# Constant rows of the key stack written by a DMA instead of a GpSimd memset

### Which function is being tuned?

```python
h = take(embeddings, x) @ project_kernel                 # [8, 256, 256]
h = h + linear_attention(layernorm(h))                   # 32 heads of 8, relu q k v
# masked softmax attention, 16 heads of 16
sim = cosine(q[:, 5:], guide).mean(heads)                # scaled by min and max over all 8 batches
pos = sim > 0.9
l = where(key_mask, q * scale @ k.T, -inf)               # a class of keys for each class of queries
out = softmax(l) @ v
h = h + out @ W_proj + b_proj
```

### What was edited?

The memset of k_st rows 96 to 99 on GpSimd is gone. SyncE issues one more DMA behind its weight loads: it copies ones from two partitions of the bf16 tile `warm` (filled by VectorE as its first instruction) to rows 98 and 99 for all 16 heads, and counts on the semaphore that already collects the parts of the stack. The memsets of the other constants stay, and TensorE waits for four of them instead of five.

```diff
-        NLOAD = 2 * KC * sum(RUNS)
+        NLOAD = 2 * KC * sum(RUNS) + 1
...
             sp.dma_start(b_ffn[:, :], ffn_bias.unsqueeze(0).to_broadcast([P, C])).then_inc(bias_in, 16)
 
+
+            sp.wait_ge(const_dve, 1)
+            sp.dma_start(k_st[ROW_MAX:ROWS, :, :],
+                         warm[0:2, 0:S].unsqueeze(1).to_broadcast([2, FH, S])).then_inc(stack_in, 16)
...
             for i, (dst, value) in enumerate(((q_st[ROW_CLASS:ROW_MAX, :, S:NQ], -1.0),
                                               (q_st[ROW_CLASS:ROW_CLASS + 1, :, S:NQ], 0.0),
-                                              (k_st[ROW_CLASS:ROWS, :, :], 1.0),
                                               (v_st[:, :, :, FD:2 * FD], 1.0),
                                               (v_st[:, :, :, FD + 1:FD + 2], 2.0))):
...
-            pe.wait_ge(st_const, 5)
+            pe.wait_ge(st_const, 4)
```

### What does the profiler show before the change?

The page is one execution under the profiler, slowest core; times in us unless marked ns, Lnnn a source line. Parts: engine busy times, 40 slices in busy tenths (PEclk is TensorE's granted clock), DMA queues, the critical chain, the costliest instruction groups (busy, mean ns, idle before and its releaser), DMA issues.

```text
span 121.0 us, 2569 instructions; the slowest of 8 cores (118.0 to 121.0 us)
## 1 busy us (share of the span) xinstructions
PE 107.2 (89%) x945; PEld 80.7 (67%) x945; DVE 86.8 (72%) x288; ACT 59.0 (49%) x125; POOL 43.6 (36%) x63
## 2 busy tenths in 40 slices
PE   4978919986989988999899999989979999999971
PEld 1543805874879877898799899979764345534540
DVE  4427880437392999999857979898975899937762
ACT  3132222317442696879629857572472013987310
POOL 2788797005870089346806184400000011100000
PEclk9999995899999999999999999999999999999999
DMA  2893985000101000101601344200000000000002
GB/s 52 190 267 81 146 219 156 27 0 3 42 23 27 0 0 3 46 5 40 131 8 31 102 108 100 58 0 0 0 0 5 10 0 1 7 3 0 0 3 87
DMA packets 7398, 5.98 MB, mean 49 GB/s; under 512 B 1021, under 2 KB 6874, under 8 KB 7386
## 3 DMA queue, kind: packets, MB, share of 16 engines
q1 hardware_dynamic: 6600, 4.65, 15.4%
q0 software_dynamic: 512, 1.05, 4.1%
q10 hardware_dynamic: 274, 0.13, 0.4%
HBM read 3.94 MB, written 0.26 MB: 35 GB/s over the span
## 4 chain that ended last, share of the span: by engine, by line
PE 70%; DVE 18%; ACT 5%; issue 4%; POOLq 0%; POOL 0%; DVEq 0%
PE ps L1160 7%; PE ps L1228 7%; PE ps L1152 6%; PE ps L1124 6%; PE ps L1195 6%; PE ps L1167 5%; DVE mx L1040 4%; PE ps L1445 4%; PE ps L1434 3%; DVE eps_sd L791 3%; PE ps L1203 2%; PE ps L1182 2%; PE ps L1320 2%; PE ps L1468 2%; PE ps L1454 2%
## 5 line engine op out<-in xcount | busy, mean ns | idle before, releaser
L333 POOL DMA_INDIRECT emb<-in_embeddings,ids x16 | 15.5, 970 | 5.0 <-issue 2.5
L378 POOL TENSOR_TENSOR gq_part<-gq_part,gq_bias 128x544 f32<-128x544 f32 x6 | 8.3, 1383 | 17.2 <-ACT gq_part L503 16.9
L1124 PE MATMUL ps<-warm 128*128 128x512 bf16 x29 | 10.8, 440 | 1.5 <-DVE warm L669 1.5
L510 ACT ACTIVATE kv<-ps,rs 128x512 f32<-128x512 f32 x16 | 10.4, 684 | 3.2 <-PE ps L1160 2.9
L1040 DVE TENSOR_REDUCE mx<-ps 128x2 f32<-128x512 f32 x16 | 10.2, 683 | 0.6 <-PE ps L1398 0.5
L647 ACT ACTIVATE ex<-ps 128x522 f32<-128x522 f32 x16 | 9.0, 603 | 1.8 <-PE ps L1434 1.7
L1195 PE MATMUL ps<-vk,q_t 128*128 128x144 f32 x64 | 9.1, 286 | 0.0
L1195 PEld LDWEIGHTS ps<-vk,q_t 128*128 128x128 f32 x64 | 8.4, 190 | 0.1
L1160 PE MATMUL ps<-qkv_emb_hi,emb_t_hi 128*128 128x512 f32 x16 | 7.0, 435 | 0.0
L1152 PE MATMUL ps<-gq_gram_hi,emb_t_hi 128*128 128x400 f32 (+1 forms) x16 | 5.4, 336 | 1.7 <-DVE emb_t_lo L726 1.3
L489 ACT ACTIVATE gq_sq<-gq 128x512 f32<-128x512 f32 x7 | 4.4, 628 | 5.0 <-DVE gq L771 3.1
(11 more groups left out here) (270 smaller groups left out, 308.5 us busy)
## 6 DMA issues: line engine op xcount, KB each, us to landing
aqkv<-in_attn_qkv_t SPq DMA_DIRECT2D x3, 256.0 KB, 5.3
q_st<-qk_parts SPq DMA_DIRECT2D x12, 64.0 KB
k_st<-qk_parts SPq DMA_DIRECT2D x12, 64.0 KB
fkv<-in_ffn_qkv SPq DMA_DIRECT2D x1, 512.0 KB, 7.7
aproj_b<-in_attn_proj_bias SPq DMA_DIRECT2D x1, 257.0 KB
fq<-in_ffn_qkv SPq DMA_DIRECT2D x1, 256.0 KB
emb<-in_embeddings,ids POOLq DMA_INDIRECT x16, 3.8
aproj_t<-in_attn_proj_t SPq DMA_DIRECT2D x1, 256.0 KB, 6.0
```

Source lines behind the costliest of these rows:

```text
L333: nc.gpsimd.indirect_dma_start(out=emb[:, n, :], out_offset=None, in_=embeddings, in_offset=bass.IndirectOffsetOnAxis(ap=ids[:, n:n + 1].b ...
L378: nc.gpsimd.tensor_tensor(gq_part[:, b % 3, :, :], gq_part[:, b % 3, :, :], gq_bias[:, :].unsqueeze(1).to_broadcast([P, T, GW]), ALU.add). ...
L510: nc.scalar.activation(kv[:, t, :, :, 0:QP].rearrange("p k j c -> p (k j) c"), ps[:, BK + t, :].rearrange("p (k c) -> p k c", c=QP), ACT.R ...
L1124: mm(ps[:, bank, :], warm[:, 0:P], warm[:, :], start=True, stop=True)
```

### How fast was the old version?

| | before |
|---|---|
| median of the timed runs | 123.8 us |
| the profiled execution, its own time | 122.69 us |
| its span (slowest core, core 5) | 121.0 us |
| spans of the eight cores | 118.0 to 121.0 us |
| TensorE matmul, busy share of the span | 89% |
| VectorE, ScalarE, GpSimd, busy share | 72%, 49%, 36% |
| chain that ended last, TensorE's share | 70% |
| chain that ended last, VectorE's share | 18% |

### Did it help?

Run time went down by 3.3%.

| | before | after |
|---|---|---|
| median of the timed runs | 123.75 us (4 runs) | 120.03 us (4 runs, 118.96 to 120.36) |
| ratio, 95% interval | | 0.967 [0.959, 0.975] |
| the profiled execution, its own time | 122.69 us | 120.36 us |
| spans of the eight cores | 118.0 to 121.0 us | 115.8 to 118.6 us |
| start of the bias product on TensorE, core 5 | 17.82 us | 15.48 us |

The kernel is 3.7 us faster, where 2.3 us were forecast.

What follows compares the result with a forecast made beforehand. The prediction took the chain that ended last, mostly TensorE after its idle wait for VectorE's copy, as the bound: 123.8 - 2.1 (earlier start) - 0.2 (clock) = 121.5 us, range 120.2 to 122.8.

Steps and rivals of the forecast that it cites:

- the memset was not itself on the path: The 3.51 us GpSimd memset has slack behind it; removing it helps only through what VectorE and TensorE wait for.
- VectorE stands still while the memset runs: During the memset VectorE does nothing: a two-column tensor_scalar of 149 ns takes 3.31 us, and the sum and copy end late.
- TensorE would start its bias product: Without the memset TensorE, idle 2.50 us for the copy, starts at 15.5 to 15.9 instead of 17.82 us, gaining 1.9 to 2.3.
- The memsets of the value stack: The two v_st memsets fall into the freed stretch; holding VectorE for their whole 0.78 us, they make TensorE's start 15.9 us.
- little of it would be absorbed later: The idle time is on the chain that ended last, mostly TensorE from there on, so little of the gain is lost.
- the half clock behind the idle stretch: After TensorE's idle stretch the core read ran at granted clocks 0.66 over 2.2 us and 0.50 over 1.2, losing 1.35 us.
- the DMA would cost next to nothing: The added DMA moves 16 KB, needed only at the logits some 70 us later; its cost is near nothing.
- the slowest core would win only 0.2 us beyond its earlier start: Of the 1.35 us clock loss only 0.2 us counts for the slowest core, since not every core shows it.
- 2.1 were counted for the start: The term for TensorE's earlier start in the sum: 2.1 us, from a gain of 1.9 to 2.3 us.

### Why the prediction had the main mechanism right and the gain too small

The main cause of the measured outcome is the hold: while GpSimd's 3.51 us memset ran, a tensor_scalar or a copy of VectorE could not run, and TensorE waited for the copy. Three runs show it. With a memset of the same size alone put back into the changed kernel the time went from 120.0 to 123.6 us (0.8% under the kernel before by the ratio, a rest that no run explains). With the memset kept but moved to a stretch in which VectorE had neither of the two to do, the time was 119.86 us. With the memset left where it was and the three VectorE operations written as tensor_tensor, it was 120.36 us, and the two-column scale took 0.14 us inside the memset instead of 3.31 us.

Point by point:

- That the memset was not itself on the path, but VectorE's hold was: right. GpSimd did the same work in the kernel with the memset moved, which was as fast.
- That VectorE stands still while the memset runs: too wide. On a core where the memset overtook a sum of 128 x 512 elements, the sum took its usual 0.68 us, and with the three operations written as tensor_tensor all of them ran inside the memset at 0.14 to 0.42 us. Of the forms that met the memset only tensor_scalar and copy were held.
- That TensorE would start its bias product (the first product that reads the copied bias) at 15.5 to 15.9 instead of 17.82 us: right on the core that the forecast read, 15.48 us. The memsets of the value stack, priced at up to 0.4 us, held the clamp (VectorE's maximum of the variance with zero, two operations ahead of the scale) 0.4 us.
- That little of it would be absorbed later: right. Between the two profiled executions the start came 1.7 to 1.8 us earlier on cores 1, 3 and 4, and their spans shrank by 1.6 to 1.8 us; on core 2 the start came 3.4 us earlier and the span shrank by 3.3 us. On core 5, the slowest before, the start came 2.3 us earlier and the span shrank by 3.9 us (121.0 to 117.1 us): the 1.6 us between these two are the half clock behind the idle stretch, which this core had before and not after.
- That the DMA would cost next to nothing: right. With the memset moved and no DMA the time was the same.
- That the slowest core would win only 0.2 us beyond its earlier start, as its share of the clock: wrong, and this is the step that failed. The forecast read a half clock behind the idle stretch on the slowest core, worked out 1.35 us for it, and then counted a small part since other cores did not show it. The time is that of the slowest of eight cores, so what counts is whether some core has it, not how many. The execution that it read was also a quick one (122.69 us), with this half clock on one core. In nine executions of the kernel before, those that the ratios use, the slowest core ended at 121.8 us in the mean and the quickest at 118.5 us in the median; in the four of the changed kernel they ended at 118.1 and 115.9 us. So the quickest core won 2.6 us, where 2.1 were counted for the start, and the slowest won 1.1 us more than the quickest, where 0.2 were counted.
- How much of these 1.1 us is the clock: open. In all 19 executions of the kernel before on that chip the slowest core had a mean granted clock of at most 0.981, and no core at 0.995 or more ended after 120.5 us. With nine extra products put into the idle stretch alone, the hold kept, the half clock behind the stretch was gone from all eight cores of the profiled execution, the slowest core ended 1.1 us earlier (120.7 us in the mean, nine executions), and the quickest 0.4 us earlier. Against that, the time of this run fell by only 0.5%, with an interval that touches none: 0.5 us more than in any other kernel lay between the span of the slowest core and the time, and no run explains them. And with an idle stretch made by three extra sums on VectorE in the changed kernel, the half clock was back on four of eight cores, but the slowest core ended only 2.5 us after the quickest (119.8 and 117.3 us), where it is 2.2 us in the changed kernel and 3.3 us in the kernel before. So it is shown that the clock has a share, and its size is not.
- What the forecast did not have: which operation the memset catches. It read the core on which the scale was caught, where the sum of 0.7 us lay in the memset's shadow: the scale, the sum and the copy all ended within 0.2 us of its end. On another core of the same trace the clamp ahead of it started 0.6 us after the memset instead of 0.4 us before it, so the clamp was caught, everything behind it came after the memset, and TensorE started at 18.53 us; after the change that core started at 15.15 us and won 3.3 us of span (119.1 to 115.8 us). With the clamp alone written as tensor_tensor no core started after 17.74 us, but the time of that run (122.48 us, ratio 0.956 to 1.016) does not show what that was worth.

The range ended at 120.2 us and the time was 120.03 us. The gain of 3.7 us is thus the earlier start of TensorE, 1.7 to 2.3 us on a core whose scale was caught and which had no half clock ahead of it, and for the rest the half clock behind the idle stretch on the slowest core and the later start where the clamp was caught. Between these last two the runs do not divide it cleanly. Part of the clock's loss stayed: after the change the slowest core (118.6 us, mean granted clock 0.964) had its half clock at 12 to 18 us, ahead of the changed place, and started its bias product at 18.08 us. Before the change such a core lost little by it, since it would have waited for the held copy anyway: the same core started at 17.80 us and ended at 118.3 us, with a granted clock of 0.50 at 12 to 14 us.

Beside this measured hold stands a rule. The Trainium skill, page "SBUF — State Buffer", section "Who interferes with whom", says that copy, cast and tensor_scalar can take the port pair that VectorE shares with GpSimd, that whichever comes first has it for the whole instruction and the other blocks fully, and that a VectorE instruction with two inputs in SBUF is in the way only of a GpSimd instruction that reads SBUF. The traces agree: 3.31 us for a two-column tensor_scalar beside the memset, 0.14 us for the same scale as a tensor_tensor. On who comes first they do not agree by the recorded starts: a scale that is recorded as starting 0.04 us ahead of the memset was held all the same, for 3.57 us. The same section of the Trainium skill says that tensor_reduce never contends on this chip; a sum of 0.68 us that a memset overtook kept its length, which agrees.

### What carries over to other kernels?

Where a tiny VectorE operation has one instance twenty times as long as its median, look for the GpSimd instruction that ends at the same moment, and move it, or write the VectorE operation in another form; either gave the whole gain here, without a DMA. On several cores price an idle stretch of TensorE for the worst core: its length, plus what a half clock behind it costs (1.6 us on the slowest core here), since one core that has it can set the time. And read the held stretch on all cores, in more than one execution, before taking its length from one: a shift of 1 us between two engines decided here which operation was caught.

### What did the runs show of the hardware?

- The hold depends on the operation, not on its size: 128 x 2 elements were held 3.3 us, as was a copy of 128 x 256; tensor_tensor (0.14 us for two columns), tensor_reduce (0.68 us) and reciprocal (0.17 us) ran beside the same memset at their usual length.
- A memset is not alone in this. In the changed kernel a GpSimd tensor_tensor still holds the scale of a later batch (timeline of core 5), for 1.03 us where it takes 0.15; nothing was tried against it:

```profile
47.82 1.37 POOL L381 TENSOR_TENSOR gq_part<-gq_part,gq_bias 128x544 f32<-128x544 f32 x1 [2.08 <-ACT gq_part L506]
...
48.18 1.03 DVE L794 TENSOR_SCALAR eps_sd<-sd 128x2 f32<-128x2 f32 x1
```

- TensorE idle for 1.76 to 2.97 us at this place was followed by a granted clock of 0.50 (1.2 of 2.4 GHz) on 16 of 26 cores, and on none of 38 cores that idled up to 1.61 us there. Seven of the 16 are of one execution of 124.68 us, of the kernel with the memset put back, whose median is 123.6 us; without it they are 9 of 19. Of two cores that idled 1.76 us each in one execution, one kept its clock and the other fell.
